# Cross-attention on eight cores: load order, the loop order of the first context chunk, query splits among the folds, and the place of one output-weight tile

**Profile.** One profiled execution on the slowest core, in us unless ns is written; L12 is line 12 of the kernel. 1 busy time (PEld: TensorE's weight loads), 2 busy tenths in 40 slices (PEclk: granted clock), 3 DMA queues, 4 the chain that ended last, 5 costly groups with the idle time before them and its releaser, 6 DMA issues.

```text
span 335.2 us, 6048 instructions; the slowest of 8 cores (330.4 to 335.2 us)
## 1 busy us (share of the span) xinstructions
PE 309.5 (92%) x2404; PEld 233.1 (70%) x2404; DVE 202.0 (60%) x273; ACT 193.7 (58%) x368; POOL 137.4 (41%) x106
## 2 busy tenths in 40 slices
PE   2979989999969999999999999999999999899996
PEld 2969978999959987565566566565665655566674
DVE  1569892406927997676675857758667664530053
ACT  3375772427711136685784766866867856955620
POOL 2000531011500113574576386475465745836610
PEclk9999999999997999999999999999999999999999
DMA  6998969997093000493791981972985806935833
GB/s 146 277 319 211 258 194 242 250 258 214 3 211 71 0 0 2 84 195 97 133 212 28 171 188 34 191 166 55 174 238 125 160 0 128 197 119 98 154 125 127
DMA packets 22635, 49.07 MB, mean 146 GB/s; under 512 B 2768, under 2 KB 12496, under 8 KB 22608
## 3 DMA queue, kind: packets, MB, share of 16 engines
q1 hardware_dynamic: 18000, 31.92, 35.9%
q0 software_dynamic: 4608, 16.78, 26.9%
HBM read 23.82 MB, written 3.15 MB: 80 GB/s over the span
## 4 chain that ended last, share of the span: by engine, by line
PE 72%; DMA 9%; DVE 8%; ACT 3%; issue 3%; POOL 2%; SPq 1%; ACTq 0%; POOLq 0%
PE bank L964 15%; PE bank L950 15%; PE first L937 14%; PE first L997 7%; DMA wq_raw<-in_wq 5%; PE bank L859 5%; DVE part_max L715 4%; PE bank L849 4%; PE bank L978 4%; PE first L859 3%; PE bank L861 2%; DMA k_stack<-keys 2%; POOL chunk L425 2%; PE first L849 2%; DMA ctx_raw<-in_ctxT 2%
## 5 line engine op out<-in xcount | busy, mean ns | idle before, releaser
L715 DVE TENSOR_REDUCE part_max<-first 128x1 f32<-128x804 f32 x128 | 121.6, 982 | 33.3 <-PE first L937 32.4
L596 ACT ACTIVATE probs<-bank 128x512 f32<-128x512 f32 (+1 forms) x208 | 112.9, 597 | 38.6 <-PE bank L950 35.9
L937 PE MATMUL first<-k_stack,q_stack 96*128 96x402 f32 x256 | 69.4, 360 | 10.1 <-DVE part_max L715 6.2
L950 PE MATMUL bank<-q_stack,k_stack 128*128 128x512 f32 (+1 forms) x208 | 75.0, 418 | 1.2 <-ACT probs L596 1.2
L451 POOL TENSOR_TENSOR run_sum<-probs 128x1024 f32<-128x1024 f32 x24 | 59.6, 2485 | 35.7 <-ACT probs L596 23.7
L937 PEld LDWEIGHTS first<-k_stack,q_stack 96*128 96x128 f32 x256 | 45.1, 191 | 26.1 <-DVE part_max L715 13.8
L964 PE MATMUL bank<-probs,values 128*32 128x256 f32 (+1 forms) x832 | 51.5, 383 | 0.0
L950 PEld LDWEIGHTS bank<-q_stack,k_stack 128*128 128x128 f32 (+1 forms) x208 | 37.1, 185 | 20.6 <-issue 10.3
L449 POOL DMA_DIRECT2D run_sum<-probs x32 | 28.0, 876 | 41.0 <-DMA run_sum<-probs 27.6
L964 PEld LDWEIGHTS bank<-probs,values 128*32 128x32 f32 (+1 forms) x832 | 23.7, 109 | 22.2 <-ACT probs L596 8.1
L418 POOL TENSOR_TENSOR values<-v_parts 128x256 f32<-128x256 f32 (+1 forms) x13 | 9.6, 735 | 65.2 <-ACT v_parts L536 65.2
(11 more groups left out here) (85 smaller groups left out, 333.5 us busy)
## 6 DMA issues: line engine op xcount, KB each, us to landing
run_sum<-probs POOLq DMA_DIRECT2D x32, 512.0 KB, 5.3
k_stack<-keys SPq DMA_DIRECT2D x24, 201.0 KB, 4.4
wq_raw<-in_wq SPq DMA_DIRECT2D x7, 512.0 KB, 9.6
ctx_raw<-in_ctxT SPq DMA_DIRECT2D x16, 192.0 KB, 8.0
q_stack<-q_scr SPq DMA_DIRECT2D x24, 128.0 KB, 3.9
wo_raw<-in_wo SPq DMA_DIRECT2D x5, 512.0 KB, 5.2
wq_raw<-in_wkv SPq DMA_DIRECT2D x8, 256.0 KB, 5.0
ctx_raw<-in_ctxT SPq DMA_DIRECT2D x16, 128.0 KB, 4.9
```

Of the source, the lines that this page charges most:

```text
L596: nc.scalar.activation(probs[0:rows, t, h * BANK:(h + 1) * BANK], second[j % NSB][0:rows, :], ACT.Exp, scale=SCALE).then_inc(exp_done, 1)
L715: nc.vector.tensor_reduce(part_max[:, u, half:half + 1], first[:, 2 * half:2 * half + 2, 0:CH], AX.XY, ALU.max).then_inc(first_read, 1)
L937: last = nc.tensor.matmul(first[:, c, 0:CH], q_stack[n % NS][0:S3, u * P:(u + 1) * P], k_stack[n % NS][0:S3, c * CH:(c + 1) * CH], start=T ...
L950: nc.tensor.matmul(second[j % NSB][0:rows_of(kt), :], k_stack[n % NS][:, kt * P:kt * P + rows_of(kt)], q_stack[n % NS][:, h * BANK:(h + 1) ...
```

**Old kernel.**

| quantity | value |
|---|---|
| device time, median of 3 (lowest to highest) | 334.48 us (333.84 to 336.5) |
| the profiled execution: its time, span of its slowest core | 337.33 us, 335.2 us |
| busy TensorE / VectorE / ScalarE / GpSimd | 309.5 / 202.0 / 193.7 / 137.4 us |
| read of a score pair on VectorE, L715 | 128 times, mean 982 ns |
| split of a key/value weight tile on VectorE, L696 at 33.37 us | 0.69 us |
| low part of a first-chunk tile on GpSimd, L425 | 5 times, mean 1460 ns |
| first chunk on TensorE ends | 59.7 us |
| third chunk ends; next chunk's split begins | 82.3 us; 82.96 us |
| key stacks in the chain: issue, then the transfer TensorE waits for | 91.20 us, 92.46 to 100.05 us |

**Task.**

```python
def lin(x, W, A, B):                       # R = 16, SCALING = 2
    return x @ W + SCALING * (x @ A @ B)
q = lin(x, Wq, Aq, Bq)                     # x (4, 512, 1024); 32 heads of 32
k = lin(ctx, Wk, Ak, Bk)                   # ctx (4, 1601, 1024); 8 key heads of 32
v = lin(ctx, Wv, Av, Bv)
p = softmax(q @ k.T / sqrt(32))            # each key head serves 4 query heads
out = x + lin(p @ v, Wo, Ao, Bo)
```

**Modification.** The low-rank inputs of the queries are loaded and split after contraction step 6 in place of 2 and 3, the fold inputs after step 7. Only four of the eight folds stand ahead of the first keys. The first context chunk is loaded tile by tile beside the key/value weights, and its loop runs with the contraction step outside: both key tiles of step k, fold k + 4, and the three value tiles five steps behind. ScalarE and VectorE split one query bank after each of the steps 2 to 5 of the weights; GpSimd takes four low parts of the first chunk in place of five. The query stores stand behind the loads of the third chunk, the query stacks behind those of the fourth; two output-weight tiles are loaded behind the fifth chunk, and the third behind the key stacks, split by ScalarE and VectorE among the last values. First scores begin after eight steps of the late stage in place of four.

```diff
--- before.py
+++ after.py
@@ -121,14 +121,17 @@
 FIRST_KEYS = K_UNIT[NC - 1, 0] + 1
 
 
-FOLDS_BEFORE = {(6, 0): (0, 1), (6, 4): (2,), (7, None): (3,), (7, 0): (4,), (7, 4): (5,), (KT, 0): (6,)}
-CTX_ON_POOL = 5
-CTX_BEHIND = {3: (0,), 4: (1,), 5: (2, 3), 6: (4, 5), 7: (6, 7)}
-XA_AFTER = 3
+LORA_AT, FOLD_AT = 6, KT - 1
+FOLDS_BEFORE = {(7, 2): (0,), (7, 6): (1,), (KT, 0): (2,)}
+FOLDS_AHEAD = 4
+CTX_ON_POOL = 4
+QUERIES_FROM = 2
+VALUES_BEHIND = 5
+WO_AMONG_VALUES = 2
 V_ORDER = [*range(NT - 2), NT - 1, NT - 2]
 V_FIRST = STARTS[LATE]
 LATE_STEPS = [(None, k) for k in range(KT)] + [(i, k) for i in range(V_FIRST, NT - 1) for k in range(KT)]
-NO_PAIRS = 4
+NO_PAIRS = KT
 V_STEPS = ((0, 1, 2), (3, 4, 5), (6, 7))
 assert KEY_ORDER[-1] == V_ORDER[-1]
 
@@ -333,34 +336,27 @@
                         sp.dma_start(wq_raw[:, 0, wq_piece(i)], wq[0:P, wq_piece(i)]).then_inc(wq_piece_loaded[i], 16)
                 else:
                     sp.dma_start(wq_raw[:, k % WQ_RAW, :], wq[k * P:(k + 1) * P, :]).then_inc(wq_loaded[k % WQ_RAW], 16)
-                if k == 2:
+                if k == LORA_AT:
                     load_lora(aq, bq)
-                if k == 3:
+                if k == FOLD_AT:
                     sp.dma_start(fold_a_raw[:, :], fold_a_in).then_inc(fold_loaded, 16)
                     sp.dma_start(fold_b_raw[:, :], fold_b_in).then_inc(fold_loaded, 16)
             for k in range(KT):
                 sp.wait_ge(wq_lo, wq_split(KT - WQ_RAW + k // 2))
                 sp.dma_start(wkv_raw[:, k, :], wkv_in[k * P:(k + 1) * P, :]).then_inc(wkv_loaded[k], 16)
-            for c in (0, 1):
+                load_ctx(0, k)
+            for c in (1, 2):
                 for k in range(KT):
                     load_ctx(c, k)
 ...
-            for k in range(KT):
-                load_ctx(2, k)
-            sp.wait_ge(q_ready, KT // 2)
-            load_lora(ao, bo)
-
             def load_wo(j):
                 if j >= 2:
                     sp.wait_ge(wo_lo[j - 2], 1)
                 sp.dma_start(wo_raw_of(j), wo[j * P:(j + 1) * P, :]).then_inc(wo_loaded[j % 2], 16)
 
-            for j in range(2):
-                load_wo(j)
-
             def stack_keys(n):
 
                 s, m, at = n % NS, n // GM, n % GM * HD
@@ -375,19 +371,22 @@
                     sp.dma_start(q_stack[n % NS][r * HD:(r + 1) * HD, :].bitcast(F32).rearrange("d (h q) -> d h q", h=GH),
                                  by_row[:, part]).then_inc(q_stacked[n % NS], 16)
 
+            for k in range(KT):
+                load_ctx(LATE, k)
+            load_lora(ao, bo)
             sp.wait_ge(q_stored, KT // 2 * 16)
             sp.wait_ge(wkv_lo, KT)
             for n in range(NS):
                 stack_queries(n)
             for k in range(KT):
-                load_ctx(LATE, k)
-            for k in range(KT):
                 load_ctx(NC - 1, k)
-            for j in range(2, WO_EARLY):
+            for j in range(WO_AMONG_VALUES):
                 load_wo(j)
             sp.wait_ge(k_lo, FIRST_KEYS)
             for n in range(NS):
                 stack_keys(n)
+            for j in range(WO_AMONG_VALUES, WO_EARLY):
+                load_wo(j)
             sp.wait_ge(v_ready, NT)
             for n in range(NKV):
                 for j, (at, _) in WO_AT.items():
@@ -518,10 +517,9 @@
                 act.wait_ge(wkv_summed, k + 1)
                 nc.scalar.activation(wkv[:, k, 0, :], wkv_raw[:, k, :], ACT.Copy).then_inc(wkv_hi, 1)
 
-            def copy_queries():
-                for i in range(KT // 2):
-                    act.wait_ge(q_ready, i + 1)
-                    nc.scalar.activation(q_pair(0, i), by_query_tile(q_bank[i]), ACT.Copy).then_inc(q_hi, 1)
+            def copy_queries(i):
+                act.wait_ge(q_ready, i + 1)
+                nc.scalar.activation(q_pair(0, i), by_query_tile(q_bank[i]), ACT.Copy).then_inc(q_hi, 1)
 
             def copy_keys(c, m):
                 t0, w = STARTS[c] * P, WIDTHS[c]
@@ -553,17 +551,16 @@
 
             for k in range(KT):
                 split_wq(k)
-                if k == 3:
+                if k == LORA_AT:
                     split_lora(0)
-                if k == 5:
+                if k == FOLD_AT:
                     split_fold()
+            copy_xa(0, xa_bank)
             for k in range(KT):
                 split_wkv(k)
-                if k == XA_AFTER:
-                    copy_xa(0, xa_bank)
-                for j in CTX_BEHIND.get(k, ()):
-                    split_ctx(0, j)
-            copy_queries()
+                split_ctx(0, k)
+                if 0 <= k - QUERIES_FROM < KT // 2:
+                    copy_queries(k - QUERIES_FROM)
             for c in range(LATE):
                 for k in range(KT):
                     split_ctx(c + 1, k)
@@ -576,10 +573,12 @@
             split_lora(1)
             for i, (c, m) in enumerate(K_ORDER[LATE * MK:]):
                 copy_keys(c, m)
-                if i < WO_EARLY:
+                if i < WO_AMONG_VALUES:
                     wo_high(i)
             for i in range(V_FIRST, NT - 2):
                 copy_values(i)
+                if i == V_FIRST:
+                    wo_high(WO_AMONG_VALUES)
 
             def exp(n, t):
                 rows = rows_of(KEY_ORDER[t])
@@ -696,11 +695,10 @@
                 nc.vector.tensor_tensor(wkv[:, k, 1, :], wkv_raw[:, k, :], wkv[:, k, 0, :].bitcast(F32),
                                         ALU.subtract).then_inc(wkv_lo, 1)
 
-            def low_queries():
-                for i in range(KT // 2):
-                    dve.wait_ge(q_hi, i + 1)
-                    nc.vector.tensor_tensor(q_pair(1, i), by_query_tile(q_bank[i]), q_pair(0, i).bitcast(F32),
-                                            ALU.subtract).then_inc(q_lo, 1)
+            def low_queries(i):
+                dve.wait_ge(q_hi, i + 1)
+                nc.vector.tensor_tensor(q_pair(1, i), by_query_tile(q_bank[i]), q_pair(0, i).bitcast(F32),
+                                        ALU.subtract).then_inc(q_lo, 1)
 
             def low_keys(c, m):
                 t0, w = STARTS[c] * P, WIDTHS[c]
@@ -761,20 +759,20 @@
 
             for k in range(KT):
                 split_wq(k)
-                if k == 3:
+                if k == LORA_AT:
                     split_lora(0)
-                if k == 5:
+                if k == FOLD_AT:
                     split_fold()
+            low_xa(0, xa_bank)
             fold(0)
             for k in range(KT):
                 if k + 1 < KT:
                     fold(k + 1)
-                if k == XA_AFTER:
-                    low_xa(0, xa_bank)
                 split_wkv(k)
-            for k in range(CTX_ON_POOL, KT):
-                split_ctx(0, k)
-            low_queries()
+                if k >= CTX_ON_POOL:
+                    split_ctx(0, k)
+                if 0 <= k - QUERIES_FROM < KT // 2:
+                    low_queries(k - QUERIES_FROM)
             for c in range(LATE):
                 for k in range(KT):
                     split_ctx(c + 1, k)
@@ -785,13 +783,15 @@
             split_lora(1)
             for i, (c, m) in enumerate(K_ORDER[LATE * MK:-1]):
                 low_keys(c, m)
-                if i < WO_EARLY:
+                if i < WO_AMONG_VALUES:
                     wo_low(i)
             for i in range(len(LATE_STEPS)):
                 for p in late_pairs(i):
                     read_pair(p)
                 if i == KT - 1:
                     low_keys(*K_ORDER[-1])
+                if i == 2 * KT + NO_PAIRS // 2:
+                    wo_low(WO_AMONG_VALUES)
             for n in range(NKV):
                 for t in range(NT):
                     if n >= 1 and t in RECIP_SLOTS:
@@ -888,7 +888,7 @@
                                         lora_xa[:, :], start=False, stop=True, skip_group_check=True)
                 if m % 2:
                     last.then_inc(q_ready, 1)
-            fold_product(KT - 1)
+            fold_product(FOLDS_AHEAD - 1)
 
 
             copied = {0: (q_lo, 1), 1: (q_lo, 2), 2: (q_lo, 3), 3: (q_lo, 4), 4: (xa_lo, 1),
@@ -914,7 +914,16 @@
                 v_product(i, k)
 
 
-            for c in range(LATE):
+            for k in range(KT + VALUES_BEHIND):
+                if k < KT:
+                    for m in range(MK):
+                        keys_of(0, m, k)
+                if k + FOLDS_AHEAD < KT:
+                    fold_product(k + FOLDS_AHEAD)
+                if k >= VALUES_BEHIND:
+                    for i in range(ENDS[0]):
+                        values_of(i, k - VALUES_BEHIND)
+            for c in range(1, LATE):
                 for m in range(MK):
                     for k in range(KT):
                         keys_of(c, m, k)
```

**Effect.** The edit saved 0.5% of the run time.

The changed kernel takes 333.88 us (median of 20 runs, 332.51 to 335.19) against 335.14 us for the kernel before in 20 runs of its own beside it; the ratio is 0.995, 95% interval 0.9933 to 0.9966. So it is faster, by 1.3 us in the medians and 1.7 us by the ratio, and not by 5.2. The profiled execution took 333.86 us; its slowest core is now core 4, with a span of 332.1 us (the eight: 328.9 to 332.1; before: 330.4 to 335.2). A few executions, two of the 19 of the kernel before beside the last two runs for example, fell in a slower state of the chip at a lower clock, and ratios and comparisons of spans leave them out.

A forecast was written before the change was run, and what follows sets the result against it. TensorE was taken as the bound, busy 309.5 of 335.2 us. Query stage and first chunk together 1.7 us plus key stacks 3.5 us gave 5.2 us, so 334.5 - 5.2 = 329.3 us, range 326 to 332.6 us in 8 of 10 cases.

The forecast's parts named there:

- The query stage: Before the first keys: TensorE's waits of 1.79 and 0.67 us for split query weights go, 2.4 us.
- The first chunk: First context chunk: 1.6 us of GpSimd waits go, VectorE paces; about 1.7 of 2.4 + 1.6 us stay.
- VectorE's list of 16.6 us: First chunk, from the first fold: eight folds, eight weight splits, four chunk splits, four query splits; VectorE done near 51 us.
- The key stacks: Late stage: 3.2 us wait and most of 1.7 us slow clock go, 4.9 us; about 3.5 left after VectorE.
- The way to the other side: First chunk and late stage: longer VectorE handshakes, fallen clock, all given back, about 335 us; within 1% had 0.27.

The follow-up runs named there:

- the last two runs: Changed kernel with VectorE's third output-weight tile split moved into the main loop's first key head: 336.03 us, ratio 1.0004; changed kernel unaltered beside it: 334.24 us, ratio 0.9946.

**Why the prediction was wrong.**

The prediction was 5.2 us faster, 329.3 us in a range of 326 to 332.6; measured were 333.88 us against 335.14, ratio 0.995 (0.9933 to 0.9966). The direction was right, the size was not.

- **The query stage: right.** It was said that TensorE's two waits for split query weights (1.79 and 0.67 us on core 7) go when the low-rank inputs load later. They are gone on all eight cores, where they had been 1.3 to 2.7 us together. TensorE's first key product came 3.2 us earlier (39.9 to 36.7 us, median of eight cores); 1.6 us of that are the four folds (the low-rank products of the key and value weights, 0.4 us each) that now stand behind it. In their place six cores of the profiled execution wait 0.2 to 1.5 us for the split fold inputs.
- **The first chunk: right in kind, its gain too large.** It was said that the waits on GpSimd go, that the new loop is paced by VectorE's list of 16.6 us, and that it ends near 58 us. On core 4 that list ran from 34.26 us to about 50.7, which is 16.5 us. The agreement is partly luck: where nothing disturbed them, four items took 2.27 us in place of the 2.76 that had been summed, and a wait of 0.97 us for a fold and three weight splits slowed beside GpSimd filled the difference. TensorE then had 8.6 us left on that core, not about 7, and the chunk ended at 59.3 us there (58.3 in the median). And 59.7, against which the gain was taken, was core 7's figure; the median before was 59.3, so 1.0 us of gain was left and not 1.7. TensorE's waits in the chunk were 1.6 to 2.0 us on GpSimd and are now 1.8 us on VectorE. That VectorE sets the pace was shown by cutting four of its subtractions from 384 to 2 columns: its list became 1.5 us shorter, and the chunk took 20.5 in place of 21.5 us.
- **The key stacks: the step that failed.** It was said that TensorE's wait of 3.2 us for the three stacks of copied keys and 1.7 us of slow clock behind it go, and that VectorE gives 1.4 us back: 3.5 us net. On core 7, from which both were read, that is what happened: from the fourth chunk to the main loop it took 44.1 us before and 40.5 after (3.2 us of wait and 1.5 of slow clock less, 1.1 back). But four of the eight cores had waited only 0.7 to 1.2 us, at full clock, and had taken 40.1 to 40.6 us; they stayed at 40.4 to 40.5. So on half of the cores the step is worth nothing, as VectorE takes back what the wait had cost. With only the late part of the change (the new order of the late loads, first scores four steps later, the third output-weight tile among the last values), all eight cores took 40.4 to 40.5 us in that stretch, and the time was that of the kernel before (ratio 0.9986, 0.9959 to 1.0014): the slowest core of that execution had lost its time earlier, by a late first key product and a first chunk at a clock of 0.92.
- **The execution that it was read from.** The profiled execution took 337.33 us, against a median of 334.48 us at the time, and core 7 was its slowest. On that core the sum comes out: its main loop began at 126.36 us before and 121.11 after, 5.25 us earlier. But 5.2 us was taken off the median, in which such a core is not to be expected each time. Both numbers stood in the table.
- **What replaced the wait.** VectorE's reads of the first scores, with the split of the third output-weight tile among them, now set the late stage: with that split moved out, the stretch fell from 40.4 us to 39.4 to 39.5 us on every core, and TensorE waited for nothing in it. Starting the reads 2 us earlier did not shorten it, against what I expected: the scores then came further apart, and the split still stood in the middle of the list and waited for its tile.
- **What the prediction did not see.** The two parts depend on each other. The first part alone, with the late loads, the first scores and the third tile as before, took 338.8 us, ratio 1.0069 (1.0033 to 1.0104): the new first chunk holds its buffers until about 50 us, the loads move 66 GB/s in 40 to 50 us, and the key stacks then come up to 4.9 us late. So most of what the late part is worth, it is worth as a repair of the first.
- **The way to the other side that it named.** It was said that VectorE's handshakes in the first chunk might run longer, the clock fall there, the late stage wait for VectorE, and all be given back. Part of it came: TensorE waits 0.6 to 1.2 us for VectorE in the late stage on every core, and the clock fell in the first chunk on one core of eight (0.93; on one of eight before, too).

The main cause, then: the prediction priced the wait for the key stacks from the one core that had most of it, and on a usual core that step gives nothing, since VectorE's list of 1.0 us beyond TensorE's own 39.4 to 39.5 us stands where a wait of 0.7 to 1.2 us had stood. What a usual core keeps is about 1.0 us from the waits in the query stage. Runs of both kernels side by side show the pieces of the measured time. In 17 runs of the kernel before and 10 of the changed one the mean time fell by 1.75 us (335.70 to 333.95). Of that 0.9 us is the median core's span (331.3 to 330.4). About 0.5 us is the slowest core coming closer to the median core (2.2 to 1.7 us behind it), a difference hardly larger than its noise of 0.3 us; with the late part alone, in 10 runs beside 29 of the kernel before, it came closer by 0.8 us (2.5 to 1.7), as fits a dear wait for the stacks that is gone. The last 0.4 us lies outside the spans: the device time was 2.1 to 2.2 us longer than the slowest core's span in every run of the kernel before, and 1.7 to 1.8 in every run of the changed one. Where this comes from no run shows. The slowest core is now set elsewhere: in the profiled execution by a wait of 2.6 us behind the loading of query weights, with a clock of 0.83 in 10 to 20 us. What decides which cores wait longer for their loads was not tried.

**What to carry to other kernels.**

A wait in the profile of the slowest core is priced for the metric only when the same wait has been read on all cores and the profiled time set beside the median: here 3.2 us on one core were 0.7 on another. Work that a change moves from one stage into the next is to be taken out of both before a gain or a loss is read from milestones: 1.6 us of the 3.2 us gained in the query stage were folds that had moved. Where a wait of TensorE is taken away, add up the list of the engine that stands behind it in the same stretch, and see what its neighbours run at the place to which you move an item. And where loads go out in order behind waits for buffers, a loop that frees its buffers later delays every load behind it, so that the order of those loads belongs to the same change.

**What was not expected of the hardware.**

VectorE's subtraction of a 128x1024 tile with both operands in SBUF took 1.23 us alone, and 3.98 us when GpSimd's addition (2.71 us, as without the subtraction) had begun 0.17 us after it; it ended 1.1 us after GpSimd's addition did. On all eight cores it took 3.9 to 4.0 us. GpSimd's next addition, begun before the subtraction had ended, took 3.16 us in place of 2.39. The weight splits of the first chunk show the same in small: 0.68 us alone, 1.06 to 1.22 us where a subtraction on GpSimd overlaps them, while VectorE's folds and query splits, which read one operand from PSUM, stayed at 0.67 to 0.68 us beside it. The Trainium skill, on its page "SBUF — State Buffer", section "Who interferes with whom", says that a VectorE instruction with two SBUF inputs contends with a GpSimd instruction that reads SBUF, because its second input comes through a read interface that the two share. The trace agrees in that VectorE finished 1.1 us after GpSimd's addition, about the length of a split by itself.

TensorE's clock fell after quite short waits: on the cores of the kernel before that waited 1.8 to 3.2 us for the key stacks it did (0.96 granted over the late stage), on those that waited 0.7 to 1.2 us it did not (1.00). The length of one wait does not settle it: in the first chunk of the kernel before the clock fell on core 6 (0.92), where no single wait was longer than 0.7 us, and core 1 kept its full clock in the query stage with waits of 1.9 and 1.7 us.
